# Inverse transforms of a spectral-convolution block: high and low halves stacked in the contraction

**Profile.** How to read it: one execution, slowest core, us unless ns; L and a number is a source line. 1 busy time by engine, 2 the same in 40 slices (tenths; PEclk the granted TensorE clock), 3 DMA queues, 4 the chain that set the end, 5 groups by cost and what they waited for, 6 DMA issues and landing times. The chain is left out here.

```text
span 2292.1 us, 63040 instructions
## 1 busy us (share of the span) xinstructions
PE 1577.6 (69%) x25398; PEld 1192.3 (52%) x25398; DVE 1856.6 (81%) x3150; ACT 1379.5 (60%) x1315; POOL 554.8 (24%) x263
## 2 busy tenths in 40 slices
PE   0046565656656663345539999898998989989997
PEld 0045565555556663344536555555655555655553
DVE  7699999999999961114638898899998989889998
ACT  1477777777877850016815666566665656656665
POOL 0077777777878750000000000000000000000000
PEclk9987777777778785556669999999999999999999
DMA  7955555655556557872467999999898999989999
GB/s 313 364 205 202 197 195 194 207 193 195 196 190 210 195 209 217 292 243 59 102 120 164 254 261 257 248 254 268 247 262 239 264 249 267 245 241 261 253 269 262
DMA packets 411428, 519.28 MB, mean 227 GB/s; under 512 B 30992, under 2 KB 327184, under 8 KB 408080
## 3 DMA queue, kind: packets, MB, share of 16 engines
q1 hardware_dynamic: 266768, 371.88, 54.0%
q10 hardware_dynamic: 144384, 143.31, 22.6%
HBM read 346.27 MB, written 168.83 MB: 225 GB/s over the span
## 5 line engine op out<-in xcount | busy, mean ns | idle before, releaser
L1072 ACT ACTIVATE act_out<-c_ps,bn_shift,inv 128x1024 f32<-128x1024 f32 x256 | 307.9, 1204 | 357.1 <-PE c_ps L1148 250.7
L1122 PE MATMUL w_ps<-iw,zrow 65*128 65x256 f16 x3072 | 401.7, 283 | 100.8 <-DVE zrow L965 58.9
L422 POOL TENSOR_TENSOR g_lo<-x_or_w,g_hi 128x3584 f16<-128x3584 f32 x64 | 448.6, 7010 | 18.4 <-DVE g_hi L352 15.1
L1148 PE MATMUL c_ps<-whole,taps 128*32 128x512 bf16 x3120 | 411.7, 394 | 3.6 <-ACT act_out L1072 3.3
L1148 PE MATMUL c_ps<-split,taps 128*32 128x512 bf16 (+2 forms) x3168 | 411.7, 387 | 0.0
L1009 DVE SCALAR_TENSOR_TENSOR y<-w_ps,out_scale,y 128x512 f32<-128x512 f32 x512 | 360.1, 741 | 58.6 <-PE w_ps L1122 58.6
L1122 PEld LDWEIGHTS w_ps<-iw,zrow 65*128 65x128 f16 x3072 | 290.4, 101 | 219.5 <-DVE y L1009 97.2
L443 ACT ACTIVATE x_or_w<-x_or_w,shift,rstd 128x1024 f32<-128x1024 f32 x256 | 296.8, 1230 | 140.0 <-POOL shift L416 140.0
L1016 DVE SCALAR_TENSOR_TENSOR y<-act_out,cols,y 128x1024 f32<-128x1024 f32 x256 | 327.0, 1279 | 6.7 <-ACT act_out L1072 2.6
L323 DVE BATCH_NORM_STATS2 st<-x_or_w 128x6 f32<-128x512 f32 x512 | 309.5, 678 | 12.5 <-DMA x_or_w<-x 12.5
L521 PE MATMUL y_ps<-bh,g_hi 128*128 128x68 f16 x4096 | 246.6, 209 | 17.7 <-issue 14.1
(11 more groups left out here) (80 smaller groups left out, 1848.3 us busy)
## 6 DMA issues: line engine op xcount, KB each, us to landing
x_or_w<-x SPq DMA_DIRECT2D x64, 2048.0 KB, 9.3
y<-x SPq DMA_DIRECT2D x512, 256.0 KB, 5.8
out<-y ACTq DMA_DIRECT2D x512, 256.0 KB, 5.2
x_or_w<-w_pairs SPq DMA_DIRECT2D x64, 512.0 KB, 7.3
s<-spec SPq DMA_DIRECT2D x64, 260.0 KB, 4.4
wt<-w SPq DMA_DIRECT2D x8, 2048.0 KB, 22.8
w_pairs<-w_piece SPq DMA_DIRECT2D x16, 1024.0 KB, 4.1
spec<-so ACTq DMA_DIRECT2D x64, 138.1 KB, 4.0
```

What stands on the lines that cost most here:

```text
L422: nc.gpsimd.tensor_tensor(g_lo[:, k % 2, LO_DVE:UC, :], xin[:, k, LO_DVE:UC, :], g_hi[:, k % 2, LO_DVE:UC, :], ALU.subtract).then_inc(lo_p ...
L1072: nc.scalar.activation(act_out[:, q, :, :], c_ps[q][:, :, :], ACT.Relu, bias=shift[:, :], scale=inv[:, :]).then_inc(relu_done, 1)
L1122: ins = nc.tensor.matmul(w_ps[q % 2][:, c, :], zrow[:, i, s, h0:h0 + 4, :].rearrange("v h c -> v (h c)"), iw[0:V, l, :], start=n == 0, sto ...
L1148: ins = nc.tensor.matmul(c_ps[q][32 * r:32 * r + 32, to:to + m, :], taps[lanes, r, kx, :], tile[lanes, b:b + m, kx:kx + W], start=kx == 0, ...
```

**Timings so far.**

| what | value |
|---|---|
| median of 3 runs | 2304.33 us (2297.37 to 2310.89) |
| profiled execution: time | 2293.89 us |
| profiled execution: span | 2292.1 us |
| TensorE matmul busy over the span | 1577.6 us (69%) |
| VectorE busy | 1856.6 us (81%) |
| ScalarE busy | 1379.5 us (60%) |
| GpSimd busy | 554.8 us (24%) |
| DMA over the span | 519.28 MB, mean 227 GB/s |

**Reference program.**

```python
# layer 0: x = x + L0(group_norm(x))
X, Xr = dht2d(x), flip_periodic(dht2d(x))          # fft.real - fft.imag
Xc, Xrc = the 64 x 64 centre modes of X and Xr
total = einsum('bixy,ioxy->boxy', (Xc + Xrc) / 2, weight) \
      + einsum('bixy,ioxy->boxy', (Xc - Xrc) / 2, flip_periodic(weight))
out = dht2d(pad(total), is_inverse=True) + bias
# layer 1: x = x + L1(group_norm(x))
out = conv2d(sign(x), sign(w), 3 x 3, padding 1)
out = relu(out * inv + (beta - running_mean * inv))
```

**Patch.** The first side (`over_h`) contracts over the modes of the first axis, 64 for each of its two parts. Before, the weight tile held both parts with zeros between (`zin`, 128 x 65), and three matmuls of 256 columns made one channel. Now high and low halves of one part lie above each other in the 128 lanes; one 128-lane matmul multiplies both by the high half of the matrix, one 64-lane matmul multiplies the high half by the low half of the matrix. The two parts write lanes 0 to 63 and 64 to 127 of the result, side by side. In the second side (`over_w`) the stacked rows (32 cosine, 32 repeated or spare, 64 sine lanes) let two matmuls stand for three. To lay the halves out, GpSimd copies the loaded modes (`z_raw`) into `zin` with three additions of zero per image; it also does this once for each of the first two images before the pipeline starts. Two clears of `zin` on VectorE go away. In `mix_stage` the store tile `zf` has channels outermost and the modes innermost, one evacuation is multiplied by a constant, and one store replaces two; the load of an image is four transfers for two.

```diff
@@ constants
-    ih = np.stack(halves(x), 1)
+    hi, lo = halves(x)
+    ih = np.stack([np.tile(hi[:64], (2, 1)), np.tile(hi[64:], (2, 1)), lo], 1)
@@ mix_stage
-            zf = sb("zf", [128, 2, 2, 33, C], F16)
+            zf = sb("zf", [128, 2, 2, C, 33], F16)
...
-                            nc.scalar.copy(out(0), cells).then_inc(z_hi, 1)
+                            nc.scalar.mul(out(0), cells, scale).then_inc(z_hi, 1)
@@ inverse_stage
-        ih = sb("ih", [128, 2, H], F16)
+        ih = sb("ih", [128, 3, H], F16)
-        zin = sb("zin", [128, 2, 2, V, C], F16)
-        zrow = sb("zrow", [V, 2, 2, H, C], F16)
+        z_raw = sb("z_raw", [128, 2, 2, C, 33], F16)
+        zin = sb("zin", [128, 2, 2, C, 64], F16)
+        zrow = sb("zrow", [128, 2, 2, H, C], F16)
...
@@ gpsimd
+                def spread(j, i, wait):
+                    pool.wait_ge(z_in[i], 64 * (j + 1))
+                    if wait:
+                        pool.wait_ge(dft_h, CHUNKS * (2 * j + i - 1))
+                    for part, to, of in ((slice(0, 2), 0, 0), (slice(0, 1), 32, 1), (slice(1, 2), 32, 0)):
+                        m = part.stop - part.start
+                        nc.gpsimd.tensor_tensor(zin[:, i, part, :, to:to + 32].rearrange("p s c m -> p (s c) m"),
+                                                z_raw[:, i, part, :, of:of + 32].rearrange("p s c m -> p (s c) m"),
+                                                nothing[:, :].unsqueeze(1).to_broadcast((128, m * C, 32)), ALU.add).then_inc(z_spread, 1)
...
+                        if k == 4 and not (isinstance(j, int) and j == JOBS - 1):
+                            spread(j + 1, i, wait=True)
@@ vector, z_low
-                    nc.vector.scalar_tensor_tensor(out=zrow[:, i, 1, :, four], in0=h_ps[:, :, :].rearrange("v c h -> v h c"),
+                    nc.vector.scalar_tensor_tensor(out=zrow[0:96, i, 1, :, four], in0=h_ps[0:96, :, :].rearrange("v c h -> v h c"),
@@ tensor
-                SPLIT = ((0, 0), (0, 1), (1, 0))
...
-                        pe.wait_ge(z_in[i], 32 * (j + 1))
+                        pe.wait_ge(z_spread, 3 * (2 * j + i + 1))
...
                     for c in range(OC):
-                        for n, (s, l) in enumerate(SPLIT):
-                            ins = nc.tensor.matmul(h_ps[:, c, :], zin[:, i, s, :, k * OC + c], ih[:, l, :],
-                                                   start=n == 0, stop=n == 2)
+                        for lanes_of in ((slice(0, 128), slice(0, 128)), (slice(0, 64), slice(64, 128))):
+                            for part, lanes in enumerate(lanes_of):
+                                first = lanes.stop - lanes.start == 128
+                                ins = nc.tensor.matmul(h_ps[64 * part:64 * part + 64, c, :], zin[lanes, i, part, k * OC + c, :],
+                                                       ih[lanes, part if first else 2, :], start=first, stop=not first)
...
-                            for n, (s, l) in enumerate(SPLIT):
-                                ins = nc.tensor.matmul(w_ps[q % 2][:, c, :], zrow[:, i, s, h0:h0 + 4, :].rearrange("v h c -> v (h c)"), iw[0:V, l, :],
-                                                       start=n == 0, stop=n == 2)
+                            rows_of = (128, 96)
+                            for l in range(2):
+                                ins = nc.tensor.matmul(w_ps[q % 2][:, c, :], zrow[0:rows_of[l], i, l, h0:h0 + 4, :].rearrange("v h c -> v (h c)"), iw[0:rows_of[l], l, :],
+                                                       start=l == 0, stop=l == 1)
```

More of the change, by code:

```diff
@@ L54 @@
 RING = 4
-Z_HALVES = ((slice(0, 64), 33), (slice(64, 128), 32))
+ROOT2 = (1393, 985)
 def halves(x):
@@ L97, in constants @@
     w = np.arange(W)[None]
-    x = np.concatenate([np.cos(ang(F0 + np.array(vc)[:, None], w)), np.sin(ang(F0 + np.array(vs)[:, None], w))])
+    (cos_hi, cos_lo), (sin_hi, sin_lo) = (halves(np.round(f(ang(F0 + np.array(of)[:, None], w)), 15)) for f, of in ((np.cos, vc), (np.sin, vs)))
+    assert not cos_lo[0].any()
     iw = np.zeros((128, 2, W), np.float16)
-    iw[:V, 0], iw[:V, 1] = halves(np.round(x, 15))
+    iw[0:32] = cos_hi[0:32, None]
+    iw[32:63, 0] = cos_lo[1:32]
+    even = np.arange(W) % 2 == 0
+    iw[63] = np.sign(np.round(np.cos(ang(F0, np.arange(W))), 15)) * np.where(even, ROOT2[0], ROOT2[1]) / 1024
+    iw[64:96] = sin_hi[:, None]
+    iw[96:128, 0] = sin_lo
     c = p % 32
@@ L707, in mix_stage @@
             PICKS_ACT = 4
-            z_hi, z_lo = sem("z_hi"), sem("z_lo")
+            z_hi, z_lo, spare_set = sem("z_hi"), sem("z_lo"), sem("spare_set")
             stored = [sem(f"z_stored{i}") for i in range(2)]
@@ L713, in parts @@
                 lower, upper = slice(0, 64), slice(64, 128)
-                return ((lambda l: zf[:, i, l, 0:32, :].rearrange("p (q e) c -> p e q c", q=4), v_ps[i][:, 0:8, :, :]),
-                        (lambda l: zf[lower, i, l, 32, :], v_ps[i][lower, 8, 0, :]),
-                        (lambda l: zf[upper, i, l, 0, :], v_ps[i][upper, 8, 0, :]))
+                return ((lambda l: zf[:, i, l, :, 0:32].rearrange("p c (q e) -> p c q e", q=4), v_ps[i][:, 0:8, :, :].rearrange("p e q c -> p c q e"), 1.0),
+                        (lambda l: zf[lower, i, l, :, 32], v_ps[i][lower, 8, 0, :], 1024 / ROOT2[0]),
+                        (lambda l: zf[upper, i, l, :, 0], v_ps[i][upper, 8, 0, :], 1.0))
             def all_images(eng, pick, image):
@@ L742, in _ @@
                             sp.wait_ge(z_lo, 3 * (2 * j + i) + 3)
-                            for lanes, columns in Z_HALVES:
-                                sp.dma_start(zfreq[2 * j + i, lanes, :, 0:columns * C],
-                                             zf[lanes, i, :, 0:columns, :].rearrange("p l m c -> p l (m c)")).then_inc(stored[i], 16)
+                            sp.dma_start(zfreq[2 * j + i, :, :, :], zf[:, i, :, :, :].rearrange("p l c m -> p l (c m)")).then_inc(stored[i], 16)
                     for i in range(2):
-                        sp.wait_ge(stored[i], 32 * (NB // 2))
+                        sp.wait_ge(stored[i], 16 * (NB // 2))
                 @block.tensor
@@ L792, in image @@
                         b = 2 * j + i
-                        for n, (out, cells) in enumerate(parts(i)):
+                        for n, (out, cells, scale) in enumerate(parts(i)):
                             dve.wait_ge(z_hi, 3 * b + 3)
@@ L796, in image @@
                                 dve.wait_ge(z_lo, 3 * b + 2)
-                            nc.vector.tensor_tensor(out(1), cells, out(0), ALU.subtract).then_inc(z_lo, 1)
+                            if scale == 1.0:
+                                nc.vector.tensor_tensor(out(1), cells, out(0), ALU.subtract).then_inc(z_lo, 1)
+                            else:
+                                nc.vector.scalar_tensor_tensor(out=out(1), in0=cells, scalar=scale, in1=out(0), op0=ALU.mult, op1=ALU.subtract).then_inc(z_lo, 1)
+                    for i in range(2):
+                        ins = nc.vector.memset(zf[64:128, i, :, :, 32], 0.0)
+                    ins.then_inc(spare_set, 1)
+                    dve.wait_ge(spare_set, 1)
                     all_images(dve, pick, image)
@@ L813, in image @@
                         if not first:
-                            act.wait_ge(stored[i], 32 * j)
-                        for n, (out, cells) in enumerate(parts(i)):
+                            act.wait_ge(stored[i], 16 * j)
+                        for n, (out, cells, scale) in enumerate(parts(i)):
                             if n == 2:
                                 act.wait_ge(z_hi, 3 * b + 2)
-                            nc.scalar.copy(out(0), cells).then_inc(z_hi, 1)
+                            nc.scalar.mul(out(0), cells, scale).then_inc(z_hi, 1)
                     all_images(act, pick, image)
@@ L850, in inverse_stage @@
         half_r = sb("half_r", [128, 1])
+        nothing = sb("nothing", [128, 32], F16)
         tmp = sb("tmp", [128, 1])
@@ L859, in inverse_stage @@
         cut_now = sb("cut_now", [128, 2])
-        h_ps = ps("h_ps", [V, OC, H])
+        h_ps = ps("h_ps", [128, OC, H])
         w_ps = [ps(f"w_ps{i}", [128, 2, W]) for i in range(2)]
@@ L867, in inverse_stage @@
         out_done = [sem(f"out_done{k}") for k in range(CHUNKS)]
-        dft_h, z_hi, z_lo = sem("inv_dft_h"), sem("zrow_hi"), sem("zrow_lo")
+        dft_h, z_hi, z_lo, z_spread = sem("inv_dft_h"), sem("zrow_hi"), sem("zrow_lo"), sem("z_spread")
         copied = sem("copied")
@@ L894, in load_z @@
                     if wait:
[L895 to L900, removed]
+                        sp.wait_ge(z_spread, 3 * (2 * j + i - 1))
+                    for part, of in enumerate((slice(0, 64), slice(64, 128))):
+                        for l in range(2):
+                            at = 64 * ((part + l) % 2)
```

(25 more changed lines are left out.)

**Estimate beforehand.** It took TensorE and VectorE to hold each other up, with transfers the next bound. A gain capped at 43 us, against 8 us for GpSimd's first copies, was netted to about 32 us less: 2272 us, between 2240 and 2303 eight times in ten.

**Outcome.** Run time went up by 1.8%.

The changed kernel is slower: 2343.61 us (2331.99 to 2355.47, 4 runs) against 2300.99 us (4 runs), a ratio of 1.0179 with a 95% interval of 1.015 to 1.0209. The profiled execution has a span of 2334.8 us, 42.7 more than before.

A forecast was written before the change was run, and what follows sets the result against it.

The forecast's parts named there:

- The later ones have a whole image of time to hide in: GpSimd's copies inside the pipeline, after the first: hidden behind an image's time, so no cost was charged for them.
- the way to the other side: VectorE standing for all of GpSimd's copies: 16 x 8 us, 128 us lost, near 2390 us; slower had chance 0.08.
- 8 us, and the first stands wholly ahead of the pipeline: GpSimd's copies of 4096 elements an image: 8 us, the first image's lying wholly before the pipeline as a loss.
- The idle time of VectorE, 0.87 us a step: VectorE's idle time per step: 0.82 us of it ends with TensorE, directly or through ScalarE; all gone would give 100 us.
- A cap of 0.34 us a step, 43 us: Transfers of 2.17 MB a step at 264 GB/s allow 8.2 us a step, which caps the gain at 43 us.
- The first side at 1.1 us a step for 1.64: TensorE's first side as 8 pairs of side-by-side 256-column matmuls, about 135 ns a pair: 1.1 us a step for 1.64.
- the convolution's rate with four side by side: The convolution's 512-column matmuls in quarters side by side, 67 ns each; the basis for estimating the first side's pairs.
- TensorE as the lighter engine: TensorE's work falls from 7.75 to about 6.2 us a step, the second side from 3.15 to 2.10.

**Why the prediction was wrong.**

It forecast 2272 us, 1.3% faster; measured were 2343.6 us, 1.8% slower.

**The main cause: GpSimd's copies hold up VectorE, which has no time to spare.** With the copies inside the loop shrunk from 4096 to 128 elements a lane and all else of the change kept, the kernel took 2281.4 us; the copies cost 62 us, 4.4 us in each of 13 images. While GpSimd runs one, VectorE's instructions that read SBUF alone (the addition of the convolution's result, the row copies) stand until it ends: the longest such addition took 4.87 us for a median of 1.28, while the additions of the transform, out of PSUM, never took more than 0.752 us. VectorE is busy 49.7 us longer than with the copies shrunk (1907.7 for 1858.0), where the profiled executions differ by 57.0; the rest are waits behind it, in eight of the 13 images with a fall of the TensorE clock. Cut into pieces of 256 elements, the same copies left 2302.9 us.

**"The later ones have a whole image of time to hide in": the step that failed.** The prediction charged the copies ahead of the pipeline (8 us) and none of the later ones, because they have time before TensorE needs them. It saw that GpSimd could slow VectorE and named that as the way to the other side, with 128 us if VectorE stood for all of it and a chance of 0.08 for any slower outcome. The mechanism was the right one and about half that size, 62 us. It belonged in the sum, where it stood at nothing: VectorE was busy 629 of 700 us before, so little of a hold on it can be made up. The kernel before, given copies that nothing reads, went from 2303.4 to 2388.9 us.

**"8 us, and the first stands wholly ahead of the pipeline": near, in part by luck.** The three copies of an image took 7.6 us alone, and ScalarE's first sign instruction (one per step of the pipeline) starts 9.8 us later. But the first side's first matmul moved by 9.0 us, from 1158.1 to 1167.1, and 4.1 of these lie ahead of the stage, which began at 1154.0 for 1149.9 us. The copies account for only the other 4.9, as that matmul had waited for constants until then anyway. The first image also took 3.6 us longer, with a granted clock of 0.56 from 1222 to 1238 us where it had been 1.00; what kept the clock down was not tried.

**The idle time of VectorE, 0.87 us a step, taken as spread over the steps.** It is not. An image of the kernel before takes 68.26 us for 8 x 7.67 = 61.4 us of VectorE's work, and 6.2 of the 6.9 us between lie in the last two of its eight steps (9.00 and 12.56 us). In the last one the next image's second side must wait for the last piece of its first side (10 waits of TensorE in 700 us, 39.4 us in all), and the clock falls behind that wait: from 1532 to 1534 us TensorE did nothing, from 1534 to 1538 the granted clock was 0.61. The 9.00 us are the mean of 7.59 and of 10.7 to 11.9 in images where the program's loop turns, and in the one looked at, VectorE waited there for ScalarE, which waited for nothing that the profile shows. The other steps run at 7.48 to 8.39 us, nearly back to back on VectorE. So less TensorE work pays mainly at the last step: without the copies the change brought the last step to 11.12 us and the third from 8.39 to 7.93.

**"A cap of 0.34 us a step, 43 us", from transfers at 264 GB/s: not shown to be the limit.** With one product of the second side left out and nothing else changed, the kernel before took 2251.6 us, 52 us less, and moved 267 GB/s over the stretch where it had moved 255, and 272 over 82 us. So 264 was no ceiling, but it was passed by 1 to 3% only; no run shows how far the transfers could go. (The prediction's own terms, 43 less 8, make 35 us, not 32.)

**The first side at 1.1 us a step for 1.64: wrong.** It took 150.8 us in 79 steps, 1.91 us. By the starts of single matmuls in the trace, the two of a pair do start together, 3 to 4 ns apart, but the pairs follow each other every 0.223 to 0.227 us, as long as two of the old matmuls after each other, which started every 0.114 us; so 16 matmuls in 8 pairs take longer than 12 single ones, and the convolution's rate with four side by side did not carry over. Without its copies the change gives 22 us, where the second side's saving alone gives 52. Of the 26.6 us between these two kernels' profiled executions, 14.9 lie in the later start and the first image, and 10.1 in images 2 to 14. Why the pairs gain nothing was not tried. The Trainium skill, page "TensorEngine Tiling (Array Packing)", section "Tiling Modes", says that changing the tiling mode drains TensorE, and the new first side changes between 128 and 64 rows at each pair; no run here shows that as the cause.

**TensorE as the lighter engine: right, and worth little here.** Its busy time fell from 7.75 to 7.46 us a step (589.65 / 79), not to 6.2: the second side from 3.15 to 2.44 where 2.10 was forecast, the first side up.

The account of the profiled executions: 9.8 us for the later start, 3.6 for the first image, and in images 2 to 14 13 x (4.43 for the copies less 2.08 from TensorE, 68.26 to 66.18) = 30.6, less 1.3 from there to the end, make the +42.7 us measured.

**What to carry to other kernels.**

Work given to GpSimd isn't free because nobody waits for it: look at what VectorE does meanwhile, and if that engine is near full and reads SBUF alone, charge it for the GpSimd instructions that it meets (here 3.2 to 5.5 us of the 9 to 10 us of copies an image), or cut that work into short instructions (62 us became about 21 here). Moving the work to a third engine can just move the loss, where its place in that engine's order lies ahead of something the full engine needs. Before a mean idle time per step is spent in a sum, list the steps of one period: here nine tenths of it lay in two steps out of eight, for two different reasons.

**What the hardware showed that was not expected.**

A hold works both ways: GpSimd's pieces of 256 elements have a median of 633 ns and a maximum of 2772 ns, the longest where VectorE's instructions stand ahead of them.

Holding VectorE cost TensorE its clock as well. With the copies that nobody reads, TensorE did nothing from 1664 to 1668 us, and from 1668 to 1676 us the granted clock was 0.50, the lower of its two levels (1.2 GHz). A hold of 3.2 us cost the changed kernel 2.4 us where the clock stayed at 1.00.

A DMA share of 0.99 at 264 GB/s, read as the limit before, was not quite one: with one product of the second side left out, the kernel before moved 272 GB/s over 82 us at a share of 1.01.

In five images, the fourth to the twelfth by twos, the seventh step took 10.7 to 11.9 us in the kernel before, instead of 7.59. The program's loop takes two images a turn, and these are the ones behind which it turns. In the first of them ScalarE stood 5.51 us on nothing that the profile shows (first line), and VectorE waited 4.01 us for it. The waits of the kernel before also put 45.9 us of the second side's weight loads from 1500 to 2200 us on nothing shown, 19 waits and so more than the loop's turns:

```profile
1463.28 1.20 ACT L1072 ACTIVATE act_out<-c_ps,bn_shift,inv 128x1024 f32<-128x1024 f32 x1 [5.51 <-issue]
```

```profile
PEld w_ps L1122 <- issue: 45.9, 19, 6.6
```

No run tried what these waits are.
